# A two-layer transformer on one core: the inverse softmax sums of the first layer's attention go through device memory

## What was changed

The turning product, the spread copy and the copy of the turned rows are taken out. The inverse sums of pair p, a tile of 128 partitions by 2, are written by SyncE to device memory (`inv_rows`), and read back from there by a second transfer that gives every partition all 256 values. VectorE multiplies the context in two halves, one for each head, whose partitions need different values. The context products of a pair are issued in one run, five items after its first item, for wide pairs too, and the multiply comes seven items after in place of six. The ring of inverse sums grows from 2 to 4. SyncE's moves of rotated queries and the ten stacking transfers are placed between those transfers.

```diff
--- before.py
+++ after.py
@@ -304,22 +304,10 @@
     ITEMS = GROUPS * N
     width = [(i + 1) * P for _, _, i in tiles for _ in range(U)]
     chunks = [-(-w // BANK) for w in width]
-    TURN, INVERT, CONTEXT, NORMALISE = 2, 3, 4, 6
+    TURN, INVERT, CONTEXT, NORMALISE = 2, 3, 5, 7
     TOTAL = ITEMS + NORMALISE + 1
-    turns, inv_at = [], {}
-    for n in range(TOTAL):
-        m, p = n - TURN, (n - CONTEXT) // U
-        here = (n - CONTEXT) % U == 0 and 0 <= p < len(tiles)
-        room = 0 <= m < ITEMS and width[m] % BANK
-        if here and not room:
-            inv_at[p] = (len(turns), 0)
-            turns.append(("inv", p, 0))
-        if 0 <= m < ITEMS:
-            turns += [("prob", m, k) for k in range(chunks[m])]
-        if here and room:
-            inv_at[p] = (len(turns) - 1, width[m] % BANK)
+    turns = [("prob", m, k) for m in range(ITEMS) for k in range(chunks[m])]
     turn_no = {key: q for q, key in enumerate(turns)}
-    rider = {q: p for p, (q, column) in inv_at.items() if column}
     RING = 3
     SPREAD = 4
     PIECES = [(0, 4), (4, 6), (6, 7), (7, 8)]
@@ -362,9 +350,9 @@
         probT = [s.sbuf(f"probT{i}", [P, U, S], F32) for i in range(2)]
         negmax = s.sbuf("negmax", [P, 4], F32)
         total = s.sbuf("total", [P, 4, U], F32)
-        inv = s.sbuf("inv", [P, 2, U], F32)
-        inv_b = [s.sbuf(f"inv_b{i}", [P, U, HD0], F32) for i in range(2)]
-        inv_row = [s.sbuf(f"inv_row{i}", [P, P], F32) for i in range(2)]
+        inv = s.sbuf("inv", [P, 4, U], F32)
+        inv_row = [s.sbuf(f"inv_row{i}", [P, P, U], F32) for i in range(4)]
+        inv_rows = core.nc.dram_tensor("inv_rows", [len(tiles), P, U], F32).ap()
         ctxT = [s.sbuf(f"ctxT{i}", [P, HPG // U, S], F32) for i in range(2)]
         wo_g = s.sbuf("wo_g", [P, B, H * HD0 // P, D], F32)
         sign = s.sbuf("sign", [P, 2 * LAYERS * B * D], F32)
@@ -373,12 +361,14 @@
         ctx_ps = s.psum("ctx_ps", [P, BANK])
         side = s.psum("side", [P, BANK])
 
-        (scored, maxed, exped, t_done, inv_made, inv_ready, pv_done, ctx_done) = (
-            s.sem(n) for n in ("scored", "maxed", "exped", "t_done", "inv_made", "inv_ready", "pv_done", "ctx_done"))
+        (scored, maxed, exped, t_done, inv_made, pv_done, ctx_done) = (
+            s.sem(n) for n in ("scored", "maxed", "exped", "t_done", "inv_made", "pv_done", "ctx_done"))
         (projected, rope_read, valued, v_read, parts_turned, t_read, outed, o_read, roped, hi_done, lo_done, gated) = (
             s.sem(n) for n in ("projected", "rope_read", "valued", "v_read", "parts_turned", "t_read", "outed",
                                "o_read", "roped", "hi_done", "lo_done", "gated"))
         clamped = s.sem("clamped")
+        inv_out = s.sem("inv_out")
+        inv_read = [s.sem(f"inv_read{i}") for i in range(2)]
         evac = [s.sem(f"evac{i}") for i in range(2)]
         swapped = [s.sem(f"swapped{j}") for j in range(len(PIECES))]
         block = s.block()
@@ -401,15 +391,42 @@
             p, rest = divmod(n - lag, U)
             return p if rest == 0 and 0 <= p < len(tiles) else None
 
+        swaps = {}
+        for G in range(GROUPS):
+            for j, (t0, t1) in enumerate(PIECES):
+                n = (G - 1) * N + SPREAD * (t1 - 1) + 6 if G else 0
+                swaps.setdefault(max(0, n - INVERT) // U, []).append((G, j))
+
         @block.sync
         def _(sp):
-            for G in range(GROUPS):
-                for j, (t0, t1) in enumerate(PIECES):
-                    sp.wait_ge(t_read, G * TPB + t1)
-                    tokens = slice(t0 * P, t1 * P)
-                    sp.dma_start(Qs[G % 2][0:HD0, :, tokens], QK[G % 2][HD0:P, 0, :, tokens]).then_inc(swapped[j], 16)
-                    sp.dma_start(Qs[G % 2][HD0:P, :, tokens], QK[G % 2][0:HD0, 0, :, tokens]).then_inc(swapped[j], 16)
-                if G == 1:
+            def swap(G, j):
+                t0, t1 = PIECES[j]
+                sp.wait_ge(t_read, G * TPB + t1)
+                tokens = slice(t0 * P, t1 * P)
+                sp.dma_start(Qs[G % 2][0:HD0, :, tokens], QK[G % 2][HD0:P, 0, :, tokens]).then_inc(swapped[j], 16)
+                sp.dma_start(Qs[G % 2][HD0:P, :, tokens], QK[G % 2][0:HD0, 0, :, tokens]).then_inc(swapped[j], 16)
+
+            def send(p):
+                sp.wait_ge(inv_made, p + 1)
+                sp.dma_start(inv_rows[p], inv[:, p % 4, :]).then_inc(inv_out, 16)
+
+            def spread(p):
+                sp.wait_ge(inv_out, 16 * (p + 1))
+                if p >= 4:
+                    sp.wait_ge(ctx_done, p - 3)
+                sp.dma_start(inv_row[p % 4][:], inv_rows[p].unsqueeze(0).broadcast_to([P, P, U]))\
+                  .then_inc(inv_read[p % 2], 16)
+
+            for p in range(len(tiles)):
+                if p == 0:
+                    for G, j in swaps.get(p, []):
+                        swap(G, j)
+                send(p)
+                spread(p)
+                if p:
+                    for G, j in swaps.get(p, []):
+                        swap(G, j)
+                if p == 3 * TILES // 2:
                     stacked.stack(sp, ins)
 
         @block.tensor
@@ -500,33 +517,20 @@
                     for j in range(4 * k, min(4 * k + 4, i + 1)):
                         last = pe.transpose(probT_ps[q % 2][:, (j % 4) * P:(j % 4 + 1) * P],
                                             prob[m % 2][:, j * P:(j + 1) * P], c.identf[:])
-                    if q in rider:
-                        last = turn_inverse(rider[q])
                     last.then_inc(t_done, 1)
 
-            def turn_inverse(p):
-                q, column = inv_at[p]
-                pe.wait_ge(inv_ready, p + 1)
-                return pe.transpose(probT_ps[q % 2][:, column:column + P], inv_b[p % 2][:].rearrange("p h d -> p (h d)"),
-                                    c.identf[:])
-
-            def context(p, slice_no):
+            def context(p):
                 G, a, i = tiles[p]
-                if slice_no == (i < TPB // 2):
-                    if p >= 1:
-                        pe.wait_ge(ctx_done, p)
-                    done = turn_no["prob", U * p + U - 1, chunks[U * p] - 1] + 1
-                    for e in range(2):
-                        pe.wait_ge(evac[e], (done + 1 - e) // 2)
-                first = 0 if i < TPB // 2 else (i + 1) // U * slice_no
-                if i < TPB // 2 and slice_no == 0:
-                    return
-                for j in range(first, i + 1 if slice_no else (i + 1) // U):
+                if p >= 1:
+                    pe.wait_ge(ctx_done, p)
+                done = turn_no["prob", U * p + U - 1, chunks[U * p] - 1] + 1
+                for e in range(2):
+                    pe.wait_ge(evac[e], (done + 1 - e) // 2)
+                for j in range(i + 1):
                     for h in range(U):
                         last = pe.matmul(ctx_ps[h * HD0:(h + 1) * HD0, 0:P], V[G % 2][:, j, U * a + h, :],
                                          probT[p % 2][:, h, j * P:(j + 1) * P], start=(j == 0), stop=(j == i))
-                if slice_no == U - 1:
-                    last.then_inc(pv_done, 1)
+                last.then_inc(pv_done, 1)
 
             for n in range(TOTAL):
                 if n < ITEMS:
@@ -535,14 +539,11 @@
                     done = queue.index(jobs[n])
                     wait_read(pe, queue[done - 1] if done else ("turn", 6))
                     run(jobs[n])
-                p = tile_at(n, CONTEXT)
-                if p is not None and inv_at[p][1] == 0:
-                    wait_turn_bank(inv_at[p][0])
-                    turn_inverse(p).then_inc(t_done, 1)
                 if 0 <= n - TURN < ITEMS:
                     turn(n - TURN)
-                if 0 <= n - CONTEXT < ITEMS:
-                    context(*divmod(n - CONTEXT, U))
+                p = tile_at(n, CONTEXT)
+                if p is not None:
+                    context(p)
             for half in range(OUTS):
                 k = OUTS * (GROUPS - 1) + half
                 bank["output", k] = (side[:], probT_ps[0][:])[half]
@@ -560,24 +561,7 @@
                     if p >= 2:
                         eng.wait_ge(pv_done, p - 1)
                     w = min(BANK, width[m] - k * BANK)
-                    last = copy(probT[p % 2][:, h, k * BANK:k * BANK + w], probT_ps[e][:, 0:w])
-                    if q in rider:
-                        last = copy_inverse(eng, copy, rider[q])
-                    last.then_inc(evac[e], 1)
-
-        def copy_inverse(eng, copy, p):
-
-            q, column = inv_at[p]
-            if p >= 2:
-                eng.wait_ge(ctx_done, p - 1)
-            return copy(inv_row[p % 2][:], probT_ps[q % 2][:, column:column + P])
-
-        def take_inverse(eng, copy, n, e):
-
-            p = tile_at(n, CONTEXT)
-            if p is not None and inv_at[p][1] == 0 and inv_at[p][0] % 2 == e:
-                eng.wait_ge(t_done, inv_at[p][0] + 1)
```

(27 more changed lines are left out.)

## The program it belongs to

```python
qkv = jnp.einsum('bsh,hf->bsf', x, wqkv).reshape(b, s, 3, H, D)
q, k, v = (qkv[:, :, 0], qkv[:, :, 1], qkv[:, :, 2])
q = rope_alternate(q, pos)
k = rope_alternate(k, pos)
q = q / jnp.sqrt(jnp.float32(D)).astype(q.dtype)
logits = jnp.einsum('bqhd,bkhd->bhqk', q, k)
causal = jnp.where(jnp.tril(jnp.ones((s, s), dtype=bool))[None, None], 0.0, NEG_INF).astype(logits.dtype)
probs = jax.nn.softmax(logits + causal, axis=-1)
ctx = jnp.einsum('bhqk,bkhd->bqhd', probs, v).reshape(b, s, H * D)
return jnp.einsum('bsf,fh->bsh', ctx, wo)
```

## Baseline

| | us |
|---|---|
| median of 3 runs (lowest to highest) | 1316.72 (1315.86 to 1317.84) |
| profiled execution: its own time | 1315.32 |
| profiled execution: its span | 1313.5 |
| busy in the span: PE / PEld / DVE / ACT / POOL | 1117.6 / 741.2 / 855.2 / 675.8 / 342.9 |

### Its profile

How to read it: one execution, slowest core, us unless ns; L and a number is a source line. 1 busy time by engine, 2 the same in 40 slices (tenths; PEclk the granted TensorE clock), 3 DMA queues, 4 the chain that set the end, 5 groups by cost and what they waited for, 6 DMA issues and landing times. The chain is left out here.

```text
span 1313.5 us, 25798 instructions
## 1 busy us (share of the span) xinstructions
PE 1117.6 (85%) x9455; PEld 741.2 (56%) x9455; DVE 855.2 (65%) x1785; ACT 675.8 (51%) x1493; POOL 342.9 (26%) x362
## 2 busy tenths in 40 slices
PE   5799999999999999999968899577888888531798
PEld 4466666767767676676755787333333332231577
DVE  6787777777777777777762233679888883454243
ACT  3766666666666666665542111245776778500221
POOL 3433222222222222221013100581111111101672
PEclk9899999999999999999987999899999999755899
DMA  4101610000100100000005396112200000040342
GB/s 152 34 17 19 192 25 10 17 17 2 29 6 18 17 18 14 5 22 13 1 1 188 109 282 200 41 33 33 34 2 2 2 2 1 1 120 2 76 76 30
DMA packets 61987, 61.22 MB, mean 47 GB/s; under 512 B 17280, under 2 KB 52016, under 8 KB 61744
## 3 DMA queue, kind: packets, MB, share of 16 engines
q1 hardware_dynamic: 53776, 51.94, 14.7%
q0 software_dynamic: 4352, 5.38, 2.1%
q10 hardware_dynamic: 3744, 2.36, 0.6%
HBM read 40.51 MB, written 13.71 MB: 41 GB/s over the span
## 5 line engine op out<-in xcount | busy, mean ns | idle before, releaser
L608 DVE TENSOR_REDUCE negmax<-score 128x1 f32<-128x128 f32 (+7 forms) x256 | 192.3, 751 | 66.7 <-PE score L486 65.8
L721 ACT ACTIVATE prob<-score,negmax 128x128 f32<-128x128 f32 (+7 forms) x256 | 191.0, 746 | 47.6 <-DVE negmax L608 46.0
L1662 ACT ACTIVATE PT<-st 128x512 f32<-128x512 f32 (+3 forms) x360 | 154.9, 504 | 57.8 <-PE st L1564 55.5
L501 PE MATMUL probT_ps<-identf,prob 128*128 128x128 f32 x1152 | 175.1, 276 | 9.6 <-DVE probT L563 8.7
L526 PE MATMUL ctx_ps<-probT,V 128*64 128x128 f32 x2304 | 168.0, 281 | 1.5 <-DVE ctxT L625 1.5
L501 PEld LDWEIGHTS probT_ps<-identf,prob 128*128 128x128 f32 x1152 | 129.2, 141 | 54.8 <-issue 40.2
L1713 DVE TENSOR_REDUCE parts<-mx 128x2 f32<-128x1024 f32 (+3 forms) x160 | 137.4, 900 | 25.1 <-PE mx L1540 24.0
L563 ACT COPY probT<-probT_ps 128x128 f32<-128x128 f32 (+3 forms) x192 | 86.9, 453 | 124.5 <-PE probT_ps L501 95.0
L563 DVE COPY probT<-probT_ps 128x128 f32<-128x128 f32 (+3 forms) x192 | 112.3, 585 | 55.0 <-PE probT_ps L501 38.5
L526 PEld LDWEIGHTS ctx_ps<-probT,V 128*64 128x64 f32 x2304 | 121.8, 136 | 32.4 <-issue 26.7
L682 POOL TENSOR_TENSOR parts<-turned,parts 128x512 f16<-128x512 f32 x56 | 64.8, 1157 | 259.2 <-ACT parts L702 259.2
(11 more groups left out here) (293 smaller groups left out, 1958.5 us busy)
## 6 DMA issues: line engine op xcount, KB each, us to landing
w_expert<-stacked SPq DMA_DIRECT2D x24, 768.0 KB, 4.6
Qs<-QK SPq DMA_DIRECT2D x16, 256.0 KB, 3.8
stacked<-L_ffn_W SPq DMA_DIRECT2D x2, 2048.0 KB, 13.0
Qs<-QK SPq DMA_DIRECT2D x16, 128.0 KB, 2.5
Qs<-QK SPq DMA_DIRECT2D x32, 64.0 KB, 2.2
stacked<-L_ffn_W SPq DMA_DIRECT2D x8, 256.0 KB, 5.3
w_up<-L_ffn_w SPq DMA_DIRECT2D x8, 256.0 KB, 3.5
w_down<-L_ffn_w SPq DMA_DIRECT2D x8, 256.0 KB, 4.3
```

The lines of the kernel that those rows point to most:

```text
L501: last = pe.transpose(probT_ps[q % 2][:, (j % 4) * P:(j % 4 + 1) * P], prob[m % 2][:, j * P:(j + 1) * P], c.identf[:])
L608: dve.tensor_reduce(negmax[:, m % 4:m % 4 + 1], score[m % 2][:, 0:width[m]], AX_X, ALU.max, negate=True).then_inc(maxed, 1)
L721: act.activation(prob[m % 2][:, 0:width[m]], score[m % 2][:, 0:width[m]], ACT.Exp, bias=negmax[:, m % 4:m % 4 + 1], accum_out=total[:, p % ...
L1662: act.activation(PT[e % RINGS][:, r, 0:width], score_bank(n)[:, 0:width], ACT.Exp)\
```

## Forecast, written ahead of the run

TensorE was taken to bound the first layer's attention: 1316.7 us less 31 of freed work, plus 11 for the stall at the stacking transfers and 2 at the stage's end, about 1299, stated as 1300 us, range 1288 to 1314.

## Timing with the edit

New time over old: 1.114, so slower.

The kernel became slower: 1467.61 us in the median (1465.0 to 1473.6) against 1317.28 for the kernel before in the same runs, a ratio of 1.114 (95% interval 1.1116 to 1.1164). The forecast was 1300 us. The profiled execution has a span of 1466.8 us.

What follows compares the result with a forecast made beforehand.

Steps and rivals of the forecast that it cites:

- TensorE bounds the stage, and the freed work is worth 31 us: First layer's attention: TensorE busy 97.97 of 100 us; turning product 15 us, idle before it 4.7, 64 fewer context runs 11.
- A round trip of about 5 us, mostly hidden in four items of about 10 us: Inverse sums through device memory: two transfers, each landing in 2.2 us, behind four items of TensorE work before their use.
- Nothing on the clock: The prediction's sum for the attention stage held no term for a change of the granted clock.
- A stall of 11 us where ten transfers that stack the expert weights hold SyncE's queue: Queue held 19.07 us, next pair's inverse sums behind it: 19 plus 5 us against some 13 us of work.
- The second multiply on VectorE stays off the path: VectorE, busy 75.49 of 100 us, gains a multiply, loses the spread copy and half the turned rows' copies; no cost.
- The strongest way to the other side: Pairs of few blocks: round trip outlasts its cover, TensorE stalls some 0.3 us in each of 128 pairs; 1330 us; slower 0.17.

## Looking back

### Why the prediction was wrong

The change made the kernel 11.4% slower where 1300 us, 1.3% faster, was forecast. The main cause is that each pair's inverse sums make two transfers, a write to device memory and a read back, which land late and in series: SyncE waits for every write to land before it issues that pair's read and the next pair's write. With landings of 4.9 us (write) and 4.3 us (read) a pair takes 5.9 us where it took 4.8. More than half of the loss comes from reading rows the moment they have landed, into 128 partitions at once. With the read pointed at rows written one pair earlier and nothing else changed the kernel took 1381 us instead of 1468, and the landings fell to 3.4 us (write) and 3.0 us (read). With the fresh rows read into 16 partitions only it took 1383 us.

The parts, from ratios to the kernel before: with no transfers and the multiply of the context at its old place, six items after the pair's first, 31 us less than before; the multiply one item later 51 us more; two transfers, with older rows, 44 us more (1.0481 less 1.0146); the freshness of the rows 87 us more (1.114 less 1.0481). Each part is the difference of two neighbouring kernels, so they add up to the measured 150 us by construction, and the order in which they are taken can shift them: the multiply at six items was not run with the transfers in place. The stall at the stacking transfers is inside the 44 us, the lower clock inside both of the last two.

Point by point:

- **TensorE bounds the stage, and the freed work is worth 31 us: right.** The product that turned the inverse sums, the wait before it, and the context products in one run instead of two halves were put at 15, 5 and 11 us. With the transfers left out and the multiply at its old place the kernel took 1290.3 us against 1321.2: 31 us, the interval reaching from 26 to 37. TensorE's busy time in the stage fell from 598.5 to 563.9 us. The split of the three was not measured, and the 11 us are not what their rows give: 0.88 us for 12 products and 1.09 for 16 leave 0.25 us beside the products of a run, 16 us for 64 runs. The turning product was rightly taken at the 0.12 us until the next product starts: at its own 286 ns the sum would have been 53 us. That it hit 31 so exactly is in part luck.
- **A round trip of about 5 us, mostly hidden in four items of about 10 us: wrong, and the step that failed.** The 2.2 us for each transfer came from copies of 64 KB inside the core's own memory, which had the queue to themselves. The write to device memory and the 128-fold read take 4.9 and 4.3 us, 9.2 together, and the window has nothing left for queueing. Worse, the sum looked at one trip and not at the rate. In the changed kernel a write is issued 0.6 us after a read and lands 4.9 us later, and only then comes the next read: 5.5 us a pair at least, over the 4.8 that a pair took before. With the 2.2 us of the forecast the same order would have cost 2.8 us a pair, by the same estimate, and would have stayed hidden; it is the late landings that turn the serial queue into the bound. With eight items between the inverse and its use instead of four the kernel did not recover (1510 us). With the next write issued ahead of the read as well it took 1374 us, but then the rows were no longer fresh either.
- **Nothing on the clock: a term left out, of at most 30 us.** The clock was granted in full for the whole stage before, and is 0.95 after, with 80 us of the stage at 1.2 GHz. It is lowest around the longest stall: in 50 us (190 to 240 us) in which TensorE was busy for 28.1 it was 0.76. The waits are there without it: in a stretch of 100 us with the full clock TensorE is busy for only 80.20, and the 108 pairs without any time at the lower clock still take 5.7 us each. For the same instructions TensorE was busy 30 us longer than in the kernel without transfers, and 30 of the 146 us that the stage lost is the most that the clock can have added in this way.
- **A stall of 11 us where ten transfers that stack the expert weights hold SyncE's queue: right in kind, too small.** The queue was held for 20.1 us, as forecast, and TensorE's longest wait, 15.6 us, is there.
- **The second multiply on VectorE stays off the path: wrong.** Its length did no harm that shows, its place did. At seven items it stands behind two RoPE products of 0.68 us each, and the one context bank passes the delay to TensorE: 43 us of waits with no transfers at all, gone when it moved one item forward. The prediction counted VectorE's busy time and not its order.
- **The strongest way to the other side: the right wait, at too small a price.** It named TensorE stalling in each pair because the round trip outlasts the work that hides it, and put the time at 1330 us, 30 us over the forecast where 168 were measured. Its 0.3 us in each of 128 pairs are 38 us, which does not give 1330 either. The multiply waited 127.5 us for the reads, 1.0 us a pair, and the misplaced multiply adds its share.

Three explanations fell on the way. That one queue carries both transfers is not the reason: with the read on ScalarE's queue the kernel took 1452 us and both landings stayed. That 128 KB stand in front of each write is not enough: the kernel that reads 128 KB of older rows took 1381 us. That the added traffic slows the engines themselves is at most a small part: the same 944 instructions of VectorE were busy for 460.5 us of the stage with the transfers and 454.1 without, the same 827 of ScalarE for 372.4 and 367.4.

What delays a read of fresh rows inside the memory or the transfer engines is open; only the condition is shown. By the trace's packet records the first packet of such a read starts 2.0 us after its issue, in the median, against 0.95 us with rows one pair older, and 1.7 us when fresh rows go to 16 partitions only.

### What to carry to other kernels

Price a trip through device memory twice: its length against the window that hides it, and its time in the queue against the period of the loop, counting each wait for a landing as time in which the queue does nothing. Take the price of a transfer from one of the same direction and shape in the same surroundings; if there is none, let the range hold double, as here 9.2 us came for 5. If a kernel must read back what it just wrote, and its pipeline is deep enough, put something between the two: with the next write issued in between, and 2 to 3 us from the landing to the read, the same two transfers landed in about 3 us each. And when an operation moves by one item in a software pipeline, read what now stands ahead of it on its engine, above all where a single bank hangs on it.
